# Other step numbers for the softmax chain inside the message loops of a graph attention kernel

### What is the reference?

```python
def gat_conv(x, src, dst, w, a_src, a_dst, bias):
    h = (x @ w).reshape(N, H, HD)
    s = jnp.sum(h * a_src, axis=-1)
    d = jnp.sum(h * a_dst, axis=-1)
    e = jax.nn.leaky_relu(s[src] + d[dst], negative_slope=0.2)
    m = jax.ops.segment_max(e, dst, num_segments=N)
    ex = jnp.exp(e - m[dst])
    denom = jax.ops.segment_sum(ex, dst, num_segments=N)
    alpha = ex / (denom[dst] + 1e-16)
    msg = h[src] * alpha[:, :, None]
    out = jax.ops.segment_sum(msg, dst, num_segments=N)
    return out.reshape(N, H * HD) + bias
...
for i in range(L):                      # L = 3
    y = gat_conv(h, src, dst, w_l[i], a_s[i], a_d[i], b_l[i])
    h = layer_norm(jax.nn.elu(y), g_l[i], bt_l[i]) + h
```

### Which lines change?

The seven parts of the chain are put ahead of other steps on VectorE and TensorE. Nothing is added or removed; ScalarE's two exponentials keep their steps.

```diff
     RELEASE = 2
-    DVE_AT = dict(zip((8, 11, 14, 17, 20, 23, 27), "ABCDEFG"))
-    PE_AT = dict(zip((7, 10, 13, 16, 19, 24), "ABCDEF"))
+    DVE_AT = dict(zip((8, 10, 12, 14, 16, 18, 24), "ABCDEFG"))
+    PE_AT = dict(zip((6, 8, 10, 12, 14, 21), "ABCDEF"))
     ACT_AT = dict(zip((20, 22), "EF"))
```

### What did one profiled run look like?

The page is one execution under the profiler, slowest core; times in us unless marked ns, Lnnn a source line. Parts: engine busy times, 40 slices in busy tenths (PEclk is TensorE's granted clock), DMA queues, the critical chain, the costliest instruction groups (busy, mean ns, idle before and its releaser), DMA issues. The chain is left out here.

```text
span 7392.2 us, 97178 instructions
## 1 busy us (share of the span) xinstructions
PE 5342.2 (72%) x22394; PEld 3811.6 (52%) x22394; DVE 4941.0 (67%) x13271; ACT 4115.3 (56%) x13250; POOL 3949.5 (53%) x3916
## 2 busy tenths in 40 slices
PE   1758888744888887458888623999987787777578
PEld 1635555433555554435555313888873566555335
DVE  5546666675777777847777676666662577787673
ACT  4458888854889897458898752333335322111132
POOL 3177777746777775677777740000000577777322
PEclk7768888876889998669999866999998898887789
DMA  5244444425444443354444422000007534333302
GB/s 169 79 131 117 117 118 118 111 86 149 117 120 119 121 119 92 115 144 119 122 118 119 112 80 89 26 17 17 26 20 263 182 114 125 106 108 99 95 14 77
DMA packets 492151, 774.74 MB, mean 105 GB/s; under 512 B 86183, under 2 KB 367735, under 8 KB 491703
## 3 DMA queue, kind: packets, MB, share of 16 engines
q0 software_dynamic: 168240, 452.12, 22.1%
q1 hardware_dynamic: 323607, 319.65, 13.7%
HBM read 634.42 MB, written 146.27 MB: 106 GB/s over the span
## 5 line engine op out<-in xcount | busy, mean ns | idle before, releaser
L1681 POOL DMA_INDIRECT gm_got<-scratch_feat,keep_src_tab x2520 | 2534.2, 1006 | 784.8 <-issue 684.2
L1892 ACT ACTIVATE gm_got<-gm_got 128x64 f32<-128x64 f32 x10080 | 2453.8, 335 | 5.5 <-DVE gm_got L1815 5.5
L1940 PE MATMUL gm_bank<-gm_got,gm_onehot 128*128 128x264 f32 x5040 | 1809.6, 466 | 388.4 <-DVE gat_acc L1838 229.7
L1940 PEld LDWEIGHTS gm_bank<-gm_got,gm_onehot 128*128 128x128 f32 x5040 | 951.2, 217 | 913.6 <-DVE gat_acc L1838 367.1
L1838 DVE TENSOR_TENSOR gat_acc<-gat_acc,gm_bank 128x264 f32 x2520 | 1072.6, 426 | 510.5 <-PE gm_bank L1940 236.6
L1014 POOL DMA_INDIRECT mix1a_got<-scratch_rel_feat,layer_rel_tab x240 | 241.8, 1008 | 1392.8 <-issue 1391.3
L1014 POOL DMA_INDIRECT mix1b_got<-scratch_rel_feat,layer_rel_tab x600 | 606.5, 1011 | 192.2 <-issue 187.3
L1064 PE MATMUL mix1b_m_bank<-mix1b_got,mix1b_onehot 128*128 128x256 f32 x1200 | 392.6, 463 | 163.1 <-DVE layer_acc L1041 141.6
L1845 DVE TENSOR_TENSOR gm_onehot<-keep_iota_row,keep_dst_tab 128x896 f32<-128x896 f32 x360 | 389.8, 1083 | 28.1 <-PE gm_bank L1940 24.4
L1064 PEld LDWEIGHTS mix1b_m_bank<-mix1b_got,mix1b_onehot 128*128 128x128 f32 x1200 | 249.1, 226 | 274.3 <-DVE mix1b_onehot L1021 176.1
L3085 PE MATMUL moe_third<-moe_w_high,moe_cuts 128*128 128x256 f32 x1600 | 317.4, 291 | 29.5 <-DVE moe_xh L2971 29.5
(11 more groups left out here) (563 smaller groups left out, 10871.9 us busy)
## 6 DMA issues: line engine op xcount, KB each, us to landing
scratch_rel_feat<-rel_out SPq DMA_DIRECT2D x50, 1024.0 KB, 6.2
gm_got<-scratch_feat,keep_src_tab POOLq DMA_INDIRECT x2520, 2.8
gm_flags<-scratch_flags SPq DMA_DIRECT2D x90, 280.0 KB
gf_feat<-scratch_feat SPq DMA_DIRECT2D x75, 256.0 KB, 3.7
gf_old<-scratch_hidden SPq DMA_DIRECT2D x75, 256.0 KB, 4.5
scratch_hidden<-gf_h SPq DMA_DIRECT2D x75, 256.0 KB, 3.5
scratch_feat<-gf_row SPq DMA_DIRECT2D x50, 260.0 KB, 3.3
gm_x<-scratch_x SPq DMA_DIRECT2D x50, 256.0 KB
```

Of the source, the lines that this page charges most:

```text
L1681: nc.gpsimd.indirect_dma_start(out=got[:, place // GROUPS, place % GROUPS * GROUP + j, 0:GAT_ROW], out_offset=None, in_=dram["feat"][layer ...
L1892: last = nc.scalar.activation(rows, rows, ACT.Copy, scale=got[:, b, i, D + h:D + h + 1])
L1940: nc.tensor.matmul(bank[i % BANKS][:, 0:GAT_SUM], onehot[:, i % HOTS, :], got[:, v[1] % B, i, :], start=True, stop=True).then_inc(s_sum, 1)
```

### How fast was the old version?

| | before |
|---|---|
| time, median of 3 | 7396.49 us (7393.55 to 7397.42) |
| time of the profiled execution | 7394.03 us |
| span of the profiled execution | 7392.2 us |
| mean granted TensorE clock | 0.846 |
| busy: TensorE matmul / VectorE / ScalarE / GpSimd | 72% / 67% / 56% / 53% |
| gathers of the message stages, GpSimd | 2520, 2534.2 us busy, 784.8 us idle just before them |

### What was predicted before the run?

The prediction took GpSimd's gathers to set the pace in the three message stages, with gains only at layer ends: 7396.5 us less 9 us (3 us a layer) gives 7387.5 us, predicted as 7388 us, range 7378 to 7397.

### What happened to the run time?

Slower: a run takes 0.71% more time than it did.

The changed kernel took 7450.24 us (median, 7444.64 to 7464.42) against 7398.07 us for the kernel before in the same session: ratio 1.0071, 95% interval 1.006 to 1.0082, 52 us slower. The profiled execution has a span of 7455.7 us, 63.5 us more than the 7392.2 us of before.

A forecast was written before the change was run, and what follows sets the result against it.

The forecast's parts named there:

- What bounds the kernel: Message stages: GpSimd's 2520 gathers, median 0.953 us, set the pace; some 0.30 us idle before each, no real buffer wait.
- The step that failed: In each window, part A waits for the last gather (10.99 us, third layer's end), giving back VectorE, TensorE and ScalarE gains.
- The way to the slower side: Per window, late TensorE sums hold gathers 0.3 us; 90 windows, 27 us, 7415 us; chance 0.04 (over 0.2% slower).
- The gain at the end of each layer: After each layer's last gather: work falling behind part E saves 3.5 us, less 0.5 us: 3 us a layer, 9 us.
- ScalarE flows through part G: Last window of each layer: ScalarE already runs through part G without waiting, so putting G at step 24 adds nothing.

### Why was the prediction wrong?

**What bounds the kernel: right, but its pace was taken as fixed.** The prediction said that GpSimd's gathers pace the message stages and that GpSimd never really waits for a freed buffer. That held: its idle before the gathers is 784.8 us before and 786.6 us after. The step that failed is the next one: that whatever the other engines gain inside a window is given back where part A, the first part of the softmax chain, waits for the gathers, because the gathers keep their own pace of 0.953 us each. That was the median; the mean was 1.006 us and the longest 2.18 us, so some 133 us (2534.2 - 2520 x 0.953 = 132.6) of the gathers' time was something else, and something that VectorE's schedule sets.

**Main cause of the 52 us.** The gathers were busy for 2534.2 us before and for 2595.8 us after, 61.6 us more, with the same idle time, and the stretches from first to last gather of the three layers grew by 63.5 us, as much as the profiled span. Call *holding* what gathers take beyond 0.953 us, counted from the 29th gather of each layer on: it is 133.2 us before and 193.0 us after. The added time is in gathers that start while VectorE is inside an operation, or a gapless block of them, that reads two tensors from SBUF; such a gather ends about 0.83 us after the block. Gathers that end so behind a one-hot build (the comparison that makes the one-hot matrices of seven steps) hold 113.8 us of excess before and 151.2 us after. The chain's new places moved those blocks against the gathers. In the second and third layer part B's scan now runs into the side work's centring (a layer norm's subtraction of the mean) and the one-hot build; the gather caught there takes 2.5 us and not 1.85, and holding at it went from 19.9 to 38.9 us. In the first layer the build ahead of step 24 now follows part G's wait for TensorE, and the gathers caught there are held 17.1 us, where before the build of that step held gathers for less than 2 us. These two places make up 36 of the 60 us of added holding; the rest is spread over other places and was not followed one by one.

That holding costs time where nothing else waits was tested in the kernel before: with the builds of the kernel before written as seven one-tensor operations, the gathers of the second and third layer lost 21.1 and 15.0 us of holding and the stretches became 19.5 and 15.0 us shorter.

The Trainium skill, SBUF — State Buffer, section "Who interferes with whom", says that a VectorE instruction with two SBUF inputs contends with a GpSimd instruction that reads SBUF, and one with at most one SBUF input, outside the two-port modes, does not. The trace agrees: 0.39 us of excess on average for gathers that start in a one-hot build of the kernel before, none for those that start in an accumulator add with one operand in PSUM. The same section infers that a two-input operation does not stall the making of gather descriptors; here gathers that started inside a build ended only 0.83 us after it, so for this indirect gather the measurement decides: it is held. The gather also reads its row numbers from an SBUF tensor, and no run separates that read from the making of descriptors.

**The way to the slower side was named with the wrong mechanism.** The prediction feared that TensorE would stand two steps from VectorE at each link (it wrote behind; the diff puts it two ahead, 6 against 8 for part A), delay its sums and leave gathers waiting for buffers, 27 us. In the changed kernel GpSimd's waits before its gathers, beyond the usual 0.305 us, are 7.4 us against 5.6 (2.4 against 0.7 without rounding). With TensorE put back to one step ahead and VectorE's new order kept, the kernel took 7473.09 us against 7406.08 for the kernel before, with 199.3 us of holding, so TensorE's place was not the cause. The feared mechanism does exist: with VectorE's numbers of before and TensorE two to six steps ahead the kernel took 8094.02 us, and GpSimd's idle before the gathers grew by 613 us. But this limit is near. The slack from the end of the sum that frees a gather's buffer to the start of that gather, the median at the place in the window pair where it is least (0.3 us means that the gather waited), was 1.4, 3.2 and 3.2 us in the three layers before and is 0.3, 1.8 and 1.8 us after. With part B on VectorE alone put back behind the build, in the changed kernel, the holding fell to 143.7 us (from 193.0), waits rose to 88.5 us, and the kernel took 7496.12 us. Undoing a place where gathers are held did not undo the loss: no run brought the changed kernel below 7450 us. So holding is what the 52 us consist of in the changed kernel, but it is not shown that they would be gone without it, and whether any spacing of the chain with parts C to E two steps apart gets them back stays open.

**The gain at the end of each layer: right in mechanism, 5 us and not 9.** From part A of the last window to the first VectorE operation of the next stage it took 50.60, 52.32 and 50.21 us before, 48.54, 51.02 and 48.47 us after: 2.1, 1.3 and 1.7 us less, where 3 us each were forecast, because two pairs of accumulator adds and a one-hot build would fall behind part E. ScalarE's first exponential comes 3.2 us earlier after part A in the third layer, but ScalarE then waits 1.04 us for the difference of part F (0.21 us before) and 0.51 us for part G (nothing before). That ScalarE flows through part G, as the prediction had it, did not hold once ScalarE had come forward.

### What carries over to other kernels?

Where a software gather on GpSimd sets the pace, compare its mean and longest duration with its median before calling its pace fixed, and look at what VectorE is doing at the starts of the long ones. A reordering on an engine with slack can slow the pacing engine with next to no added wait. And before spending effort to remove such holding, measure the slack of the next limit: here 1 to 3 us of slack stood behind it, and much of what was taken from one came back in the other.

### What did the runs show of the hardware?

- A gather on GpSimd is exposed only at its start. One that started 0.1 us into a one-hot build (1.09 us) took 1.8 us; the 39 that in the changed kernel started 0.1 to 0.4 us ahead of a build, and ran on beside it, had no excess to speak of (0.006 us on average). Adjacent two-tensor operations of VectorE count as one block: a gather that started in part B's scan was held through it, the centring and the build behind it, and took 2.84 us in all.
- Seven one-tensor operations for the same one-hot matrices kept VectorE busy for 531.9 us in place of 389.8 us and still gave the faster kernel, 7390.27 us against 7406.08 (ratio 0.9976, 0.9967 to 0.9986).
